# Counting edges by source bin in a graph network: small one-hots over 17 tiles at once

**Profiler page.** How to read it: one execution, slowest core, us unless ns; L and a number is a source line. 1 busy time by engine, 2 the same in 40 slices (tenths; PEclk the granted TensorE clock), 3 DMA queues, 4 the chain that set the end, 5 groups by cost and what they waited for, 6 DMA issues and landing times. The chain is left out here.

```text
span 7182.8 us, 148964 instructions
## 1 busy us (share of the span) xinstructions
PE 5538.1 (77%) x38765; PEld 4104.9 (57%) x38765; DVE 5196.6 (72%) x18800; ACT 2135.5 (30%) x5581; POOL 4051.1 (56%) x4115
## 2 busy tenths in 40 slices
PE   4999898655555575777777289599999999999664
PEld 2777777234444443666665144376666666666554
DVE  4888887565555524777776689588888888888676
ACT  1000000100000001000000067377777777777100
POOL 1777776057777722777775000377777777777100
PEclk7999999656666666999999655699999999999798
DMA  1333333012222210222222100344444444444343
GB/s 53 89 88 87 86 87 75 11 44 62 63 62 62 62 19 26 66 66 66 67 66 46 49 6 1 72 132 130 129 131 129 130 130 130 130 128 128 104 139 92
DMA packets 355214, 582.57 MB, mean 81 GB/s; under 512 B 100443, under 2 KB 197144, under 8 KB 355042
## 3 DMA queue, kind: packets, MB, share of 16 engines
q0 software_dynamic: 183040, 362.91, 17.8%
q1 hardware_dynamic: 172130, 219.18, 10.7%
HBM read 510.18 MB, written 71.52 MB: 81 GB/s over the span
## 5 line engine op out<-in xcount | busy, mean ns | idle before, releaser
L556 POOL DMA_INDIRECT e_rows<-table_dram,e_idx x1632 | 1596.6, 978 | 544.0 <-issue 509.1
L769 POOL DMA_INDIRECT e_rows<-table_dram,e_idx x816 | 825.5, 1012 | 248.5 <-issue 246.6
L1968 PE MATMUL bank<-x_w,x_hid 128*128 128x128 f32 x6528 | 956.1, 290 | 5.7 <-ACT x_hid L2017 5.7
L1917 POOL DMA_INDIRECT message_rows_dram<-x_row,x_pidx x816 | 803.0, 984 | 271.0 <-issue 245.6
L1909 POOL DMA_INDIRECT x_y<-flow_table_dram,x_idx x816 | 784.3, 961 | 265.5 <-issue 197.7
L1968 PEld LDWEIGHTS bank<-x_w,x_hid 128*128 128x128 f32 x6528 | 799.3, 193 | 104.8 <-ACT x_hid L2017 6.2
L812 PE MATMUL bank<-e_rows,e_hot 128*128 128x160 f32 x1632 | 439.6, 440 | 515.5 <-DMA e_rows<-table_dram,e_idx 255.6
L626 PE MATMUL bank<-e_hot,e_prod_v 128*96 128x96 f32 x4896 | 783.9, 270 | 0.0
L621 PE MATMUL bank<-e_hot,e_prod_s 128*128 128x128 f32 x3264 | 712.7, 301 | 73.6 <-DVE l_acc_x L689 46.9
L576 ACT ACTIVATE e_hid<-bank 128x256 f32<-128x256 f32 x408 | 156.4, 383 | 1934.0 <-PE bank L599 1890.9
L668 DVE TENSOR_TENSOR e_prod_s<-bank,e_rows 128x128 f32<-128x128 f32 x1632 | 462.0, 283 | 357.7 <-DMA e_rows<-table_dram,e_idx 357.3
(11 more groups left out here) (368 smaller groups left out, 10529.8 us busy)
## 6 DMA issues: line engine op xcount, KB each, us to landing
a_row<-message_rows_dram SPq DMA_DIRECT2D x204, 264.0 KB, 2.7
x_ea<-in_attr64T SPq DMA_DIRECT2D x408, 128.0 KB
x_scaled<-attn_rows_dram SPq DMA_DIRECT2D x408, 128.0 KB
e_rows<-table_dram,e_idx POOLq DMA_INDIRECT x2448, 2.5
e_attr<-in_attr64T SPq DMA_DIRECT2D x408, 64.0 KB
x_y<-flow_table_dram,x_idx POOLq DMA_INDIRECT x816
message_rows_dram<-x_row,x_pidx POOLq DMA_INDIRECT x816
e_attr<-in_attr8T SPq DMA_DIRECT2D x408, 8.0 KB
```

The costliest lines, as they stand in the source:

```text
L556: nc.gpsimd.indirect_dma_start(rows[:, k.h4, j, :], None, t.table, bass.IndirectOffsetOnAxis(ap=idx[:, k.h4, j:j + 1], axis=0)).then_inc(r ...
L769: nc.gpsimd.indirect_dma_start(rows[:, k.h4, j, :], None, t.table, bass.IndirectOffsetOnAxis(ap=idx[:, k.h4, j:j + 1], axis=0)).then_inc(r ...
L1917: nc.gpsimd.indirect_dma_start(a.rows, bass.IndirectOffsetOnAxis(ap=pidx[:, k.h2, j:j + 1], axis=0), row[:, k.h2, j, :], None).then_inc(se ...
L1968: nc.tensor.matmul(o[:, s * O:(s + 1) * O], hid[:, s, c, e], w2[:, s, c, :], start=(j % 2 == 0 and s == 0 and c == 0), stop=False, skip_gr ...
```

**Old kernel.**

| what | value |
|---|---|
| median of 3 runs | 7179.81 us (7178.78 to 7186.73) |
| the profiled execution | 7184.55 us, span 7182.8 us |
| TensorE matmul busy | 5538.1 us (77%) |
| VectorE busy | 5196.6 us (72%) |
| GpSimd busy | 4051.1 us (56%) |
| ScalarE busy | 2135.5 us (30%) |

**Reference program.**

```
edge_index = jnp.stack([src, dst])
x = x + _L0_gnn_ref(relu(layernorm(x)), ...)   # gather by src, segment_sum by dst
x = x + _L1_gnn_ref(relu(layernorm(x)), ...)   # the same
x = x + _L2_gnn_ref(relu(layernorm(x)), ...)   # the same
x = x + _L3_gnn_ref(relu(layernorm(x)), ...)   # segment_sum by src (row)
```

**Modification.** The bin number is split into a high part (`bin >> 4`, 7 values) and a low part (`bin & 15`, 16 values). VectorE makes all one-hots of both parts at once, in four quarters of two operations. Each of 48 products has the high one-hots of 17 tiles (17 x 7 = 119 columns) as weights and the low one-hots of the same tiles (17 x 16 = 272 columns) as the other operand, and accumulates in one bank. Only the 17 diagonal blocks of 7 x 16 belong to one tile each; a mask keeps these, a reduction adds them over the tiles, and one more product with a matrix of ones spreads the 112 sums over all partitions. GpSimd makes the masks. The counting of equal bins now stands ahead of the wait for the products.

```diff
-    W = TG * NBIN
+    hi_n, lo_n, pack = 7, 16, 17
+    R, C, NR = pack * hi_n, pack * lo_n, ET // pack
...
+        quarters = [(q * NR // 4, (q + 1) * NR // 4) for q in range(4)]
...
         def _(pool):
+            nc.gpsimd.memset(block_mask[:], 1.0).then_inc(S["blocks"], 1)
+            nc.gpsimd.memset(high_mask[:], 0.0).then_inc(S["blocks"], 1)
+            nc.gpsimd.memset(onesf[:], 1.0).then_inc(S["blocks"], 1)
...   # three affine_selects: block_mask twice, high_mask once
         def _(pe):
-            def step(at):
-                k = at(0)
-                pe.wait_ge(S["hot"], k.done)
-                nc.tensor.matmul(core.bank[0][:, 0:W], o.ones[:], o.hot[:, k.h4, :, :], start=False, stop=False,
-                                 skip_group_check=True).then_inc(S["counted"], 1)
-
-            run(pe, step)
...
+            for q, (a, b) in enumerate(quarters):
+                pe.wait_ge(S["hots"], 2 * q + 2)
+                for r in range(a, b):
+                    at = slice(r * pack, (r + 1) * pack)
+                    last = nc.tensor.matmul(core.bank[0][0:R, 0:C], hot_high[:, at, :].rearrange("p i h -> p (i h)"),
+                                            hot_low[:, at, :].rearrange("p i l -> p (i l)"), start=r == 0,
+                                            stop=r == NR - 1)
+            last.then_inc(S["counted"], 1)
+            pe.wait_ge(S["spread"], 1)
+            nc.tensor.matmul(core.bank[1][:, 0:hi_n * lo_n], onesf[:], placed[:].rearrange("p h l -> p (h l)"),
+                             start=True, stop=True).then_inc(S["total"], 1)
...
         def _(dve):
-            def step(at):
-                k = at(0)
-                dve.wait_ge(S["counted"], k.back4)
-                one_hots(k, S["hot"])
-
-            run(dve, step)
-            dve.wait_ge(S["total"], 1)
-            link(nc.vector.tensor_reduce(total[:], core.bank[0][:, 0:W].rearrange("p (j b) -> p b j", j=TG), AX.X,
-                                         ALU.add))
...
+            nc.vector.tensor_scalar(highI[:], binsI[:], 4, None, ALU.logical_shift_right)
+            link(nc.vector.tensor_scalar(lowI[:], binsI[:], lo_n - 1, None, ALU.bitwise_and))
+            nc.vector.tensor_copy(high[:], highI[:])
+            link(nc.vector.tensor_copy(low[:], lowI[:]))
+            for a, b in quarters:
+                at, n = slice(a * pack, b * pack), (b - a) * pack
+                for hot, value, m in ((hot_high, high, hi_n), (hot_low, low, lo_n)):
+                    nc.vector.tensor_tensor(hot[:, at, :], o.iota[:, 0:m].unsqueeze(1).broadcast_to([P, n, m]),
+                                            value[:, at].unsqueeze(2).broadcast_to([P, n, m]),
+                                            ALU.is_equal).then_inc(S["hots"], 1)
...   # the counting of equal bins, unchanged
+            dve.wait_ge(S["blocks"], 6)
+            link(nc.vector.tensor_reduce(own_high[:], high_mask[:], AX.X, ALU.add))
+            dve.wait_ge(S["counted"], 1)
+            link(nc.vector.tensor_tensor(blocks[:], core.bank[0][0:R, 0:C].rearrange("p (i l) -> p i l", i=pack),
+                                         block_mask[:], ALU.mult))
+            link(nc.vector.tensor_reduce(parts[:], blocks[:].rearrange("p i l -> p l i"), AX.X, ALU.add))
+            nc.vector.tensor_tensor(placed[:], parts[:].unsqueeze(1).broadcast_to([R, hi_n, lo_n]),
+                                    own_high[:].unsqueeze(2).broadcast_to([R, hi_n, lo_n]),
+                                    ALU.mult).then_inc(S["spread"], 1)
+            dve.wait_ge(S["total"], 1)
+            link(nc.vector.tensor_copy(total[:], core.bank[1][:, 0:NBIN]))
...   # excl, incl as before
```

More of the change, by code:

```diff
@@ L1140, in count_bins @@
     nc = core.nc
-    W = TG * NBIN
-    S = {n: core.sem(f"count_{n}") for n in ("iota", "matrices", "hot", "counted", "total", "dve")}
+    hi_n, lo_n, pack = 7, 16, 17
+    R, C, NR = pack * hi_n, pack * lo_n, ET // pack
+    S = {n: core.sem(f"count_{n}") for n in ("iota", "matrices", "blocks", "one", "bins", "hots", "counted", "spread",
+                                             "total", "dve")}
     sb = lambda n, s, d=F32: core.sb(f"order_{n}", s, d, ctx)
@@ L1158, in count_bins @@
     with ExitStack() as cctx:
[L1159 to L1163, removed]
+        cb = lambda n, s, d=F32: core.sb(f"order_{n}", s, d, cctx)
+        iotaI = cb("iota_int", [P, NBIN], I32)
+        binsI, highI, lowI = (cb(n, [P, ET], I32) for n in ("bins_int", "high_int", "low_int"))
+        high, low = cb("high", [P, ET], BF16), cb("low", [P, ET], BF16)
+        hot_high, hot_low = cb("hot_high", [P, ET, hi_n], BF16), cb("hot_low", [P, ET, lo_n], BF16)
+        block_mask = cb("block_mask", [R, pack, lo_n])
+        high_mask = cb("high_mask", [R, hi_n, pack])
+        own_high = cb("own_high", [R, hi_n])
+        onesf = cb("ones_f", [R, P])
+        blocks = cb("blocks", [R, pack, lo_n])
+        parts = cb("parts", [R, lo_n])
+        placed = cb("placed", [R, hi_n, lo_n])
+        same = cb("same", [P, NG])
+        total = cb("total", [P, NBIN])
         block = cctx.enter_context(nc.Block())
+        quarters = [(q * NR // 4, (q + 1) * NR // 4) for q in range(4)]
         @block.gpsimd
@@ L1168, in _ @@
             nc.gpsimd.iota(iotaI[:], pattern=[[1, NBIN]], base=0, channel_multiplier=0).then_inc(S["iota"], 1)
+            nc.gpsimd.memset(block_mask[:], 1.0).then_inc(S["blocks"], 1)
+            nc.gpsimd.memset(high_mask[:], 0.0).then_inc(S["blocks"], 1)
+            nc.gpsimd.memset(onesf[:], 1.0).then_inc(S["blocks"], 1)
+            pool.wait_ge(S["blocks"], 3)
+            nc.gpsimd.affine_select(out=block_mask[:], in_=block_mask[:], compare_op=ALU.is_ge, fill=0.0, base=0,
+                                    pattern=[[-hi_n, pack], [0, lo_n]], channel_multiplier=1).then_inc(S["blocks"], 1)
+            pool.wait_ge(S["blocks"], 4)
+            nc.gpsimd.affine_select(out=block_mask[:], in_=block_mask[:], compare_op=ALU.is_ge, fill=0.0,
+                                    base=hi_n - 1, pattern=[[hi_n, pack], [0, lo_n]],
+                                    channel_multiplier=-1).then_inc(S["blocks"], 1)
+            nc.gpsimd.affine_select(out=high_mask[:], in_=high_mask[:], compare_op=ALU.not_equal, fill=1.0, base=0,
+                                    pattern=[[-1, hi_n], [-hi_n, pack]], channel_multiplier=1).then_inc(S["blocks"], 1)
             nc.gpsimd.memset(o.ones[:], 1.0).then_inc(S["matrices"], 1)
-            nc.gpsimd.memset(zero[:], 0.0).then_inc(S["matrices"], 1)
             nc.gpsimd.memset(o.onef[:], 1.0).then_inc(S["matrices"], 1)
-            pool.wait_ge(S["matrices"], 3)
+            pool.wait_ge(S["matrices"], 2)
             nc.gpsimd.affine_select(out=o.below[:], in_=o.ones[:], compare_op=ALU.is_gt, fill=0.0, base=0,
@@ L1180, in _ @@
         def _(pe):
[L1181 to L1186, removed]
-            def step(at):
-                k = at(0)
-                pe.wait_ge(S["hot"], k.done)
-                nc.tensor.matmul(core.bank[0][:, 0:W], o.ones[:], o.hot[:, k.h4, :, :], start=False, stop=False,
-                                 skip_group_check=True).then_inc(S["counted"], 1)
-            run(pe, step)
-            nc.tensor.matmul(core.bank[0][:, 0:W], zero[:], o.hot[:, 0, :, :], start=False, stop=True,
-                             skip_group_check=True).then_inc(S["total"], 1)
+            for q, (a, b) in enumerate(quarters):
[9 more added lines that the diff above has]
+                             start=True, stop=True).then_inc(S["total"], 1)
         @block.vector
@@ L1203, in _ @@
             link(nc.vector.tensor_scalar(binsI[:], t.srcI[:], 5, None, ALU.logical_shift_right))
-            link(nc.vector.tensor_copy(o.bins[:], binsI[:]))
-            dve.sem_inc(S["hot"], CREDIT)
-            def step(at):
-                k = at(0)
-                dve.wait_ge(S["counted"], k.back4)
-                one_hots(k, S["hot"])
-            run(dve, step)
-            dve.wait_ge(S["total"], 1)
-            link(nc.vector.tensor_reduce(total[:], core.bank[0][:, 0:W].rearrange("p (j b) -> p b j", j=TG), AX.X,
-                                         ALU.add))
-            link(nc.vector.memset(o.excl[:], 0.0))
-            link(nc.vector.tensor_tensor_scan(o.incl[:], total[:], o.excl[:], 0.0, ALU.add, ALU.add))
-            link(nc.vector.tensor_tensor(o.excl[:], o.incl[:], total[:], ALU.subtract))
+            nc.vector.tensor_copy(o.bins[:], binsI[:])
+            nc.vector.tensor_scalar(highI[:], binsI[:], 4, None, ALU.logical_shift_right)
[8 more added lines that the diff above has]
+                                            ALU.is_equal).then_inc(S["hots"], 1)
             bins = o.bins[:].rearrange("p (g j) -> p g j", j=TG)
@@ L1227, in _ @@
                     link(nc.vector.tensor_tensor(before[:, :, j], before[:, :, j], same[:], ALU.add))
+            dve.wait_ge(S["blocks"], 6)
```

(4 more changed lines are left out.)

**After the run.** Faster: a run takes 1.0% less time than it did.

The changed kernel takes 7104.73 us (median of 4, 7100.43 to 7122.97) against 7183.27 us (median of 4) for the kernel before: ratio 0.9895, 95% interval 0.9881 to 0.9909, a saving of 78.5 us. The profiled execution took 7104.4 us.

A forecast was written before the change was run, and what follows sets the result against it. The prediction took VectorE's compares to bound the counting stage: 98 - 21 - 2.5 - 3 = about 72 us saved, with the next stage unchanged. It forecast 7,108 us, between 7,094 and 7,124, chance of faster 0.95.

The forecast's parts named there:

- the count of hand-overs: Counting block: rival that operations and hand-overs between VectorE and TensorE, 204 rounds before and 4 after, made the gain; no chance given.
- sets the pace: Counting stage: VectorE compares without a pause, 97.5 us for 204 compares, and so bounds the stage.
- The rate: VectorE's new compares: 18,768 columns at 1.08 ns take 20.3 us, about 21 us with start-up, instead of some 98 us.
- The case named for a slower end: Compares in runs of 7 and 16 columns: about 5.5 ns a column, over 100 us, whole about 7,200 us; chance of slower 0.02.
- The new short work: Counting block: four short passes splitting and casting bin numbers add about 2.5 us, the end about 3 us more.
- GpSimd's masks: Counting block: the masks GpSimd makes stay hidden under VectorE's compares.
- The longer end: End of the counting block: mask, two reductions, spreading product, small matmul and copy take about 3 us more than the old reduction.
- TensorE: hidden as forecast: Counting block: 48 products of 272 columns take about 16 us at clock 0.50, following the compares quarter by quarter.
- the last quarter: TensorE's last products: 4 us, lying under the counting of equal bins, which now comes ahead of the wait.
- The next stage: Stage behind the counting: keeps its length, GpSimd busy 820 of 1077 us and TensorE only 562.

**Why the prediction was right.**

The main cause: VectorE's compares were the limit of the counting block, and the change cut the compared columns from 79,968 to 18,768. From the first compare to VectorE's next work, 98.4 us passed before (1374.92 to 1473.27, with a wait of 0.93 us for the last product) and 20.3 us after (1378.20 to 1398.51), and the block went from 109.7 to 36.2 us. The forecast of 7,108 us stands against 7104.73 us measured. That they lie so close is in part luck: the medians differ by 78.5 us, and the block gave 73.5 us against 72 forecast. The other 5 us are less than the spread of the changed kernel's executions (7100.43 to 7122.97 us), and no run gives them a cause.

- **VectorE, not the count of hand-overs, set the pace.** The forecast said that VectorE compares without a pause and so sets the pace. With 98 places kept but compared in 17 long operations instead of 204, the compares took 84.6 us and the block 97.3 us. With the small one-hots cut into 48 rounds instead of 4, the block was 42.2 us. So columns make the difference, and operation starts are the smaller term: 12.4 us one way, 6.0 us the other.
- **The rate.** The forecast took 1.08 ns a column from a pass over 4,000 columns, and 21 us in all; 20.3 us were measured, 1.08 ns a column. Inner runs of 7 and 16 columns cost hardly more than runs of 98 in the long operations (1.06 ns). The case named for a slower end, 5.5 ns a column, did not arise; by the forecast's own terms it would have given about 7,190 us, not 7,200. The pass over 4,000 columns worked on 32-bit numbers, and the forecast gave no reason why compares of 16-bit numbers should have the same rate. The Trainium skill, VectorE: DVE Perf Modes, section "Mode 2×_1P — pack two bf16 into one 32-bit read", says that two-operand work on 16-bit data can give two results a cycle only where elements are read one next to the other. The trace agrees as far as it goes: these compares read the bin number again and again along the row and show about 1.06 ns a column, while the bf16 additions of the sort, on adjacent data, show (254 - 194) / 98 = 0.61 ns a column between their two sizes:

```profile
L1272 DVE TENSOR_TENSOR sort_half<-order_hot 128x196 bf16<-128x196 bf16 x204 | 51.9, 254 | 0.0
...
L1277 DVE TENSOR_TENSOR sort_fold<-sort_half 128x98 bf16<-128x98 bf16 x204 | 39.6, 194 | 0.1
```

- **The new short work.** Passes that split and cast the bin numbers: 2.5 us forecast, 2.5 measured (5.08 us from the block's start to the first compare, 2.62 before). That the two agree so well is partly luck: GpSimd's masks, forecast to hide under the compares, ran beside VectorE's first passes. These ended 2.55 us into the block instead of 1.81, while a wait of 0.81 us ahead of the first compare was gone. The longer end: 3 us forecast, 2.0 measured (4.23 us behind the equal bins; before, 2.21 us without them). The sum closes: 98.4 - 20.3 - 2.5 - 2.0 = 73.6 us, against 73.5 measured and 72 forecast.
- **TensorE: hidden as forecast, but the term was mis-sized.** The forecast scaled 0.474 us a product from the kernel before and held the granted clock at 0.50 (1.2 GHz), for 16 us of products and 4 us for the last quarter. That 0.474 us was VectorE's pace, not TensorE's: with the wide one-hots made in long operations, twelve of the same 392-column products took 4.08 us at the same granted clock of 0.50, 0.34 us each. And in the changed kernel the clock did not stay: it was 0.57 in the first two quarters' products and 0.85 in the last two. The 48 products were busy for 10.2 us, the last 12 for 2.66 us. Nothing hung on it here, since the counting of equal bins covers the last quarter; with that counting put back behind the wait, the block grew by 2.6 us. From the timeline with the long operations:

```profile
1387.06 4.08 PE L1184 MATMUL bank<-order_wide,order_ones 128*128 128x392 bf16 x12 [61.81 <-DVE order_wide L1199]
```

- **What the forecast did not name:** narrow compares alone would not have given the whole gain; the products had to become fewer and smaller too. With 204 products of 392 columns added to the new ones, VectorE waited 19.24 us for TensorE and the block took 55.2 us. So 54.5 us come with the narrow compares even beside the old number of products, with the granted clock at 1.00 (2.4 GHz) for most of it. The last 19.0 us are the price of the added products. Without the 48 new ones, which were busy for 7.6 us there, it would be less; no run tried that.
- **The next stage** was forecast to keep its length. From its first gather to its last, 1072.9 us passed before, 1062.1 after, and 1069.6 to 1074.5 in the four other runs. So the trace of the changed kernel is the one that stands apart, and no run ties its 10.8 us to the change.

**What to carry to other kernels.**

When an engine builds one-hots without a pause, count the columns: splitting a 98-place index into 7 x 16 places asks for 23 compares a value instead of 98, and TensorE forms the product space by itself, 17 tiles at once, at the price of a mask and of about 4.5 us for splitting the index and for the end. Long operations helped as well, but less (12.4 of 109.7 us when tried alone). Before TensorE is called busy, see whether its pace is its own: 204 products that took 97 us behind VectorE's short compares passed at 0.169 us each, at the full clock, when their data was there.

**What was not expected of the hardware.**

**TensorE looked busy and stayed at the low clock.** In the counting block before, TensorE shows as busy in 97.68 of 98.5 us with one product every 0.478 us, and the granted clock is 0.50 (1.2 GHz) throughout. With 204 products of 392 columns added to the changed kernel's 48, they come back to back: the clock is 0.72 over the first 5.5 us and 1.00 (2.4 GHz) in the 35.6 us behind them. The changed kernel's own bursts of 12 lie between; its stretches, with the clock as the first number after the busy times:

```profile
1383.30:1393.40 10.10, 5.95 (x24) 5.02 (x24) 10.10 (x6) 0.00 (x0) 0.00 (x0) 0.57 0.01 2
1393.40:1401.20 7.80, 4.26 (x24) 3.55 (x24) 7.52 (x7) 0.00 (x0) 0.00 (x0) 0.85 0.00 0
```

**Short operations of VectorE and GpSimd took longer side by side.** At the start of the block, the same shift of 816 numbers took 0.58 us before and 0.95 us after, and the same memset of ones on GpSimd 0.19 and 0.63 us. Each of the four traced kernels with GpSimd's masks shows 0.95 us for the shift, and both without them 0.58 us. First the kernel before, then the changed one, where GpSimd's masks run beside VectorE's passes (timelines):

```profile
1372.47 0.19 POOL L1170 MEMSET order_ones<- 128x128 bf16 x1
...
1372.91 0.58 DVE L1203 TENSOR_SCALAR order_bins_int<-src_idx 128x816 int32<-128x816 int32 x1
1373.09 0.56 POOL L1174 TENSOR_SCALAR_AFFINE_SELECT order_below<-order_ones 128x128 bf16<-128x128 bf16 x1
```

```profile
1373.95 0.54 POOL L1186 TENSOR_SCALAR_AFFINE_SELECT order_block_mask<-order_block_mask 119x272 f32<-119x272 f32 x1
1373.98 0.95 DVE L1222 TENSOR_SCALAR order_bins_int<-src_idx 128x816 int32<-128x816 int32 x1
...
1375.67 0.72 DVE L1224 TENSOR_SCALAR order_high_int<-order_bins_int 128x816 int32<-128x816 int32 x1
1375.90 0.63 POOL L1195 MEMSET order_ones<- 128x128 bf16 x1
```

The Trainium skill, SBUF — State Buffer, section "Who interferes with whom", says that VectorE's casts and scalar operations can take a pair of memory ports that GpSimd also needs, and that the second to come waits. These rows fit it: the shift that took 0.95 us began 0.03 us behind a select of GpSimd, and the memset that took 0.63 us began 0.23 us behind another shift, while the shift that took 0.58 us began ahead of the select beside it. No run here moved the masks to another place, so the cause is not shown.
